# Routed sublayers: first products two tiles ahead, rows loaded eight tiles ahead, second weight matrices kept on chip

**Profiler page.** One profiled execution on the slowest core, in us unless ns is written; L12 is line 12 of the kernel. 1 busy time (PEld: TensorE's weight loads), 2 busy tenths in 40 slices (PEclk: granted clock), 3 DMA queues, 4 the chain that ended last, 5 costly groups with the idle time before them and its releaser, 6 DMA issues. The chain is left out here.

```text
span 3500.9 us, 83544 instructions
## 1 busy us (share of the span) xinstructions
PE 2821.1 (81%) x28638; PEld 1995.7 (57%) x28638; DVE 2182.9 (62%) x5986; ACT 1828.4 (52%) x3516; POOL 1835.6 (52%) x1742
## 2 busy tenths in 40 slices
PE   2989878978888699926449997996888769996994
PEld 2888755745555466614326664664444436665884
DVE  3112346568887488751458886777899767885124
ACT  0445447445555466602136665775466766662442
POOL 4652755347776455444665545664043755553436
PEclk9999988999898799955569998998999889996997
DMA  9877720200110212116511112221000011222774
GB/s 322 243 222 225 215 89 23 8 26 32 39 45 34 72 65 72 55 52 184 134 37 56 51 55 94 81 87 57 1 1 1 5 27 59 75 71 83 234 240 136
DMA packets 325163, 315.44 MB, mean 90 GB/s; under 512 B 111350, under 2 KB 244889, under 8 KB 324508
## 3 DMA queue, kind: packets, MB, share of 16 engines
q1 hardware_dynamic: 283244, 261.98, 24.4%
q0 software_dynamic: 16384, 33.59, 3.1%
q10 hardware_dynamic: 25264, 16.40, 1.6%
HBM read 167.28 MB, written 60.69 MB: 65 GB/s over the span
## 5 line engine op out<-in xcount | busy, mean ns | idle before, releaser
L936 DVE TENSOR_TENSOR moe_first_tile_y<-moe_first_out_ps,moe_first_expert_w 128x256 f32<-128x256 f32 x85 | 35.9, 422 | 274.4 <-PE moe_first_out_ps L1067 274.3
L1056 PE MATMUL moe_first_hid_ps<-moe_first_tile_xT,moe_first_expert_w 128*128 128x256 f32 x680 | 166.5, 389 | 13.3 <-ACT moe_first_hid L1118 13.3
L1870 POOL TENSOR_TENSOR causal_k_blocks<-causal_k_T,headmask 128x1024 f32<-128x1024 f32 x64 | 121.3, 1897 | 99.7 <-PE causal_scores L1480 94.0
L1067 PEld LDWEIGHTS moe_first_out_ps<-moe_first_expert_w,moe_first_hid 128*128 128x128 f32 x1360 | 167.3, 194 | 6.1 <-issue 1.4
L1870 POOL TENSOR_TENSOR alibi_k_blocks<-alibi_k_T,headmask 128x1024 f32<-128x1024 f32 x64 | 121.2, 1896 | 94.2 <-PE alibi_scores L1480 90.1
L1067 PE MATMUL moe_first_out_ps<-moe_first_expert_w,moe_first_hid 128*128 128x128 f32 x1360 | 167.7, 277 | 1.1 <-ACT moe_first_hid L1118 1.1
L794 POOL DMA_INDIRECT moe_first_token_y<-slot_y,moe_first_slots x128 | 124.2, 971 | 83.6 <-issue 64.5
L1137 POOL DMA_INDIRECT slot_x<-x_tok,moe_first_slots x128 | 124.7, 974 | 81.5 <-issue 37.1
L1870 POOL TENSOR_TENSOR full_k_blocks<-full_k_T,headmask 128x1024 f32<-128x1024 f32 x64 | 120.7, 1896 | 84.5 <-PE full_scores L1480 79.6
L1118 ACT ACTIVATE moe_first_hid<-moe_first_hid_ps,moe_first_expert_w 128x256 f32<-128x256 f32 x340 | 138.7, 471 | 40.5 <-PE moe_first_hid_ps L1056 40.4
L3163 PE MATMUL L_ffn_experts<-weights_odd,x_T 128*128 128x512 f32 x256 | 141.1, 635 | 11.1 <-ACT L_ffn_expert_out L3263 11.0
(11 more groups left out here) (568 smaller groups left out, 8819.0 us busy)
## 6 DMA issues: line engine op xcount, KB each, us to landing
moe_first_expert_w<-in_L_attn_experts SPq DMA_DIRECT2D x85, 578.0 KB
moe_last_expert_w<-in_L_ffn_experts SPq DMA_DIRECT2D x53, 578.0 KB
moe_first_tile_x<-slot_x SPq DMA_DIRECT2D x85, 128.0 KB
slot_y<-moe_first_tile_y SPq DMA_DIRECT2D x85, 128.0 KB
slot_x<-blank ACTq DMA_DIRECT2D x2, 4992.0 KB, 39.1
L_ffn_tile_x<-slot_x SPq DMA_DIRECT2D x32, 256.0 KB
slot_y<-L_ffn_tile_y SPq DMA_DIRECT2D x32, 256.0 KB
moe_last_tile_x<-slot_x SPq DMA_DIRECT2D x53, 128.0 KB
```

The lines of the kernel that those rows point to most:

```text
L936: dve.tensor_tensor(y_out[:, q, :, :], out_bank[q][:, 0:SLOT_TILE].rearrange("p (s d) -> p s d", s=SPAN), over(wall[:, j % RING, 2 * FF + ...
L1056: last = pe.matmul(hid_bank[h][:, SLOT_TILE * (b % 2):SLOT_TILE * (b % 2) + SLOT_TILE], wall[:, j % RING, 128 * b:128 * b + 128], xT[:, j ...
L1067: last = pe.matmul(out_bank[j % 2][:, D * s:D * s + D], hid[:, j % 2, b, TILE * s:TILE * s + TILE], wall[:, j % RING, FF + D * b:FF + D * ...
L1870: pool.tensor_tensor(k_blocks[:, t.p, :, :], keys.to_broadcast([128, 8, TILE]), lanes.to_broadcast([128, 8, TILE]), ALU.mult).then_inc(spr ...
```

**Old kernel.**

| what | before |
|---|---|
| time, median of 3 runs | 3498.56 us (3493.57 to 3499.24) |
| the profiled execution: time, span | 3502.62 us, 3500.9 us |
| tiles of the first routed sublayer: first weight load to last second product | 87.9 to 461.4 us |
| TensorE busy | 2821.1 us (81%) |
| VectorE busy | 2182.9 us (62%) |
| ScalarE busy | 1828.4 us (52%) |
| GpSimd busy | 1835.6 us (52%) |
| SyncE's loads of expert weights | x85 and x53, 578.0 KB each |
| SyncE's loads of slot rows and stores of tiles | x85 and x53, 128.0 KB each |
| memory traffic | 167.28 MB read, 60.69 MB written |

**Task.**

```python
x = _layernorm(x + _L0_attn_ref(x, gate_w, gate_b, w1, b1, w2, b2))   # first routed sublayer: 8 experts, top 2
...                                                                  # ten more sublayers
x = _layernorm(x + _L3_ffn_ref(x, wg, W1, b1, W2, b2))                # last routed sublayer: 8 experts, top 1, capacity

def _L3_ffn_ref(x, wg, W1, b1, W2, b2):
    capacity = int(N / E * CAPACITY_FACTOR) + 1
    logits = xf @ wg
    scores = jax.nn.softmax(logits, axis=-1)
    top1 = jnp.argmax(scores, axis=-1)
...
    h = jax.nn.gelu(jnp.einsum('ecd,edf->ecf', eb, W1) + b1[:, None, :], approximate=False)
    y = jnp.einsum('ecf,efd->ecd', h, W2) + b2[:, None, :]
...
    out_flat = jnp.where(valid[:, None], gathered, 0.0) * combine_w[:, None]
```

**Modification.** The expert array is stored in another order: first matrix, both biases, then the second matrix. Only the front (644 of 1156 columns) is loaded for each tile, with a ring of six. The second matrices of all eight experts are loaded once per routed sublayer and stay on chip; TensorE reads the tile's expert number into a register before each second product and addresses them by it. Rows are loaded eight tiles ahead (ring of ten) and transposed and copied two tiles at a time. The first product runs two tiles ahead, with two more accumulation banks (those that counted the ranks before), and a ring of three for hidden tiles; stored tiles have a ring of four.

```diff
--- before.py
+++ after.py
@@ -687,9 +687,10 @@
     def by_expert(t, k):
         return t[:, 0:E * k].rearrange("p (e k) -> p e k", k=k)
 
-    W = experts.shape[2]
+    RW = FF + FB + D
     slot_x, slot_y = dram["slot_x"], dram["slot_y"]
-    RING, XRING = 5, 3
+    RING, XRING, YRING = 6, 10, 4
+    PAIR = 2 * SLOT_TILE
     sub = Sublayer(net, name)
     gate_s = sub.load([128, E], gate_w)
     gate_b_s = sub.row(gate_b, E) if gate_b is not None else None
@@ -728,27 +729,29 @@
         behind = sb("behind", [128, NT, E])
         expert_f, expert_of = sb("expert_f", [128, NT]), sb("expert_of", [128, parts, NT], I32)
 
-        wall = sb("expert_w", [128, RING, W])
+        wall = sb("expert_w", [128, RING, RW])
+        downs = sb("expert_down", [128, E, FB * D])
         x_in = sb("tile_x", [128, XRING, SPAN, D])
-        xT = sb("tile_xT", [128, 2, SLOT_TILE])
-        hid = sb("hid", [128, 2, FB, SLOT_TILE])
-        y_out = sb("tile_y", [128, 2, SPAN, D])
-
-        hid_bank = [bank("hid0_ps"), bank("hid1_ps")]
+        xT = sb("tile_xT", [128, 2, PAIR])
+        hid = sb("hid", [128, 3, FB, SLOT_TILE])
+        y_out = sb("tile_y", [128, YRING, SPAN, D])
+
         out_bank = [bank("out0_ps"), bank("out1_ps")]
         turn_bank = bank("turn_ps")
         route_bank, rank_bank, count_bank = bank("route_ps"), bank("rank_ps"), bank("count_ps")
+        hid_bank = [[bank("hid0_ps"), bank("hid1_ps")], [rank_bank, count_bank]]
 
         routed, ranked = sem("logits_ready"), sem("counts_ready")
         steps, exp_done, fixed = sem("route_steps"), sem("exp_done"), sem("constants_set")
         planned = sem("slots_planned")
         scattered = [sem(f"rows_scattered{n}") for n in range(parts)]
         w_landed = [sem(f"expert_landed{n}") for n in range(RING)]
+        downs_landed = sem("expert_down_landed")
         x_landed = [sem(f"slot_x_landed{n}") for n in range(XRING)]
         turned, turned_copied = sem("slot_x_turned"), sem("slot_xT_copied")
         hid_ready, hid_done = sem("hid_ready"), sem("hid_done")
         out_ready, out_done = sem("out_ready"), sem("out_done")
-        y_stored = [sem("slot_y_stored_even"), sem("slot_y_stored_odd")]
+        y_stored = [sem(f"slot_y_stored{q}") for q in range(YRING)]
         gathered = [sem("token_y_landed_even"), sem("token_y_landed_odd")]
         half_summed = sem("half_summed")
 
...
@@ -965,7 +968,7 @@
                     net.load_constants(sp)
                     net.load_stream(sp, hold_for_clearing=True)
                 net.next_weights(sp)
-                own = sp.alloc_register(f"{name}_expert")
+                sp.dma_start(downs[:, :, :], experts[:, :, RW:].rearrange("e p w -> p e w")).then_inc(downs_landed, 16)
 
                 def load_expert(j):
                     if j >= RING:
@@ -975,12 +978,12 @@
                         sp.wait_ge(planned, 2 * part + 1)
                     e = sp.value_load(expert_of[0:1, part, n:n + 1], min_val=0, max_val=E - 1)
                     sp.dma_start(wall[:, j % RING:j % RING + 1, :].rearrange("p o w -> p (o w)"),
-                                 experts[bass.ds(e, 1), :, :].rearrange("o p w -> p (o w)"))\
+                                 experts[bass.ds(e, 1), :, 0:RW].rearrange("o p w -> p (o w)"))\
                         .then_inc(w_landed[j % RING], 16)
 
                 def load_slots(j):
                     if j >= XRING:
-                        sp.wait_ge(turned, j - XRING + 1)
+                        sp.wait_ge(turned, (j - XRING) // 2 + 1)
                     part, n = tile_of[j]
                     if n == 0:
                         sp.wait_ge(scattered[part], 16 * top * sizes[part])
@@ -991,18 +994,18 @@
                     part, n = tile_of[j]
                     sp.wait_ge(out_done, j + 1)
                     sp.dma_start(slot_y[part][SLOT_TILE * n:SLOT_TILE * n + SLOT_TILE, :]
-                                 .rearrange("(s p) d -> p s d", p=128), y_out[:, j % 2, :, :])\
-                        .then_inc(y_stored[j % 2], 16)
-
-                for j in range(4):
+                                 .rearrange("(s p) d -> p s d", p=128), y_out[:, j % YRING, :, :])\
+                        .then_inc(y_stored[j % YRING], 16)
+
+                for j in range(5):
                     load_expert(j)
-                for j in range(3):
+                for j in range(8):
                     load_slots(j)
                 for j in range(J):
-                    if j + 3 < J:
-                        load_slots(j + 3)
-                    if j + 4 < J:
-                        load_expert(j + 4)
+                    if j + 8 < J:
+                        load_slots(j + 8)
+                    if j + 5 < J:
+                        load_expert(j + 5)
                     store_slots(j)
                     if j - 2 in after_tile:
                         tail.store(sp, after_tile[j - 2])
@@ -1037,48 +1040,64 @@
                     pe.matmul(count_bank[:, 0:n], net.ones[:, :], m, start=True, stop=True)\
                         .then_inc(ranked, 1)
 
-                def turn(j):
-                    pe.wait_ge(x_landed[j % XRING], 16 * (j // XRING + 1))
-                    if j >= 1:
-                        pe.wait_ge(turned_copied, j)
-                    for s in range(SPAN):
-                        last = pe.transpose(turn_bank[:, TILE * s:TILE * s + TILE],
-                                            x_in[:, j % XRING, s, :], net.ident[:, :])
+                def turn(m):
+                    if m >= 1:
+                        pe.wait_ge(turned_copied, m)
+                    for j in range(2 * m, min(2 * m + 2, J)):
+                        pe.wait_ge(x_landed[j % XRING], 16 * (j // XRING + 1))
+                        for s in range(SPAN):
+                            at = SLOT_TILE * (j % 2) + TILE * s
+                            last = pe.transpose(turn_bank[:, at:at + TILE], x_in[:, j % XRING, s, :], net.ident[:, :])
                     last.then_inc(turned, 1)
 
                 def hidden(j):
                     pe.wait_ge(w_landed[j % RING], 16 * (j // RING + 1))
-                    pe.wait_ge(turned_copied, j + 1)
+                    pe.wait_ge(turned_copied, j // 2 + 1)
+                    if j == 1:
+                        pe.wait_ge(steps, n_steps["rank", parts - 1])
+                    columns = slice(SLOT_TILE * (j % 2), SLOT_TILE * (j % 2) + SLOT_TILE)
                     for h in range(2):
-                        if j:
-                            pe.wait_ge(hid_done, FB * (j - 1) + 2 * h + 2)
+                        if j >= 2:
+                            pe.wait_ge(hid_done, FB * (j - 2) + 2 * h + 2)
                         for b in (2 * h, 2 * h + 1):
-                            last = pe.matmul(hid_bank[h][:, SLOT_TILE * (b % 2):SLOT_TILE * (b % 2) + SLOT_TILE],
-                                             wall[:, j % RING, 128 * b:128 * b + 128], xT[:, j % 2, :], start=True, stop=True)
+                            last = pe.matmul(hid_bank[j % 2][h][:, SLOT_TILE * (b % 2):SLOT_TILE * (b % 2) + SLOT_TILE],
+                                             wall[:, j % RING, 128 * b:128 * b + 128], xT[:, j // 2 % 2, columns],
+                                             start=True, stop=True)
                         last.then_inc(hid_ready, 1)
 
+                def expert_of_tile(j):
+                    part, n = tile_of[j]
+                    if n == 0:
+                        pe.wait_ge(planned, 2 * part + 1)
+                    return pe.value_load(expert_of[0:1, part, n:n + 1], min_val=0, max_val=E - 1)
+
                 def output(j):
+                    if j == 0:
+                        pe.wait_ge(downs_landed, 16)
+                    e = expert_of_tile(j)
                     if j >= 2:
                         pe.wait_ge(out_done, j - 1)
                     for s in range(SPAN):
                         for b in range(FB):
                             if s == 0:
                                 pe.wait_ge(hid_done, FB * j + b + 1)
-                            last = pe.matmul(out_bank[j % 2][:, D * s:D * s + D], hid[:, j % 2, b, TILE * s:TILE * s + TILE],
-                                             wall[:, j % RING, FF + D * b:FF + D * b + D], start=(b == 0), stop=(b == FB - 1))
+                            last = pe.matmul(out_bank[j % 2][:, D * s:D * s + D], hid[:, j % 3, b, TILE * s:TILE * s + TILE],
+                                             downs[:, bass.ds(e, 1), D * b:D * b + D].rearrange("p o d -> p (o d)"),
+                                             start=(b == 0), stop=(b == FB - 1))
                     last.then_inc(out_ready, 1)
 
                 for part in range(parts):
                     route(part)
                     count(part)
                 turn(0)
+                hidden(0)
+                hidden(1)
                 turn(1)
-                hidden(0)
                 for j in range(J):
```

(60 more changed lines are left out.)

**Estimate beforehand.** TensorE was taken to bound both routed sublayers; of 44.6 us removable idle time, losses of 5, 3 and 8 us left about 28: 3498.6 - 28 = 3470 us, range 3435 to 3550 us.

**Effect.** Change in run time: +0.47%.

The changed kernel takes 3513.72 us (median of 10 runs, 3504.27 to 3519.05) against 3495.61 us (11 runs, 3488.01 to 3501.95) of the kernel before beside it: ratio 1.0047, 95% interval 1.0033 to 1.006. It is slower by 16 to 18 us (0.47% by the ratio, 18.1 us between the medians), where 28 us of gain were forecast.

What follows compares the result with a forecast made beforehand.

Steps and rivals of the forecast that it cites:

- 28 us of gain: Whole kernel: removable TensorE idle time less the expected losses, about 28 us, taking 3498.6 to 3470 us.
- an exposed register read: TensorE, per tile: queue fails to cover the read; all 138 tiles paying gives about 3580 us, half exposed 3525 us.
- TensorE bounds the routed sublayers between their part starts: Both routed sublayers: TensorE busy 83.93 of 88 us between 262 and 350 us, so fewer weight bytes alone gain nothing.
- 3.96 us: Routed sublayers, 262 to 350 us: TensorE's time per tile, from 578 matmuls taken as 22.2 tiles of 26.
- Up to 44.6 us of idle time can be removed, and the look-ahead takes most of it: TensorE, whole kernel: removable waits 13.8 + 17.5 + 13.3 us; deeper row loads and earlier first products take most.
- the waits it named: TensorE: slot rows, 34.7 us in the first routed sublayer and 24.0 in the last; GELU, 13.3 us.
- SyncE blocks before a part until its scatters have landed: SyncE, up to eight tiles before a part: expert loads and stores queue behind it; 5 us in the last sublayer.
- another 8 us for part starts and closing gathers: Part starts and GpSimd's closing gathers: about 8 us more of the gain lost.
- The register read is covered by the first product before it, or else costs up to 0.79 us a tile: TensorE, per tile: a 1.89 us first product should cover the read if the queue holds enough matmuls.
- The forecast's strongest way to slower: TensorE: uncovered register read on 138 tiles, up to 109 us in all, less 28 gained: about 3580 us.
- The 2.1 MB of second matrices cost about 3 us at the start: Kernel start: this load joins the crowded start while the first tiles' own loads shrink; about 3 us.
- The closing gathers stay: Kernel end: the closing gathers on GpSimd are as long as before.

**Why the prediction was wrong.**

**The main cause.** The change made TensorE need the rows of a new part of the tokens 4 to 5 tiles before that part instead of 2, and SyncE ask for them 8 tiles before instead of 3, but left GpSimd's scatters, which make those rows, where they were. So all four starts of a second or third part stall. SyncE stands still there for 71.2 us where it stood for 1.7 before, and TensorE waits 16.36 + 1.44, 6.00, 5.74 + 1.46 and 14.95 us there, 45.95 us in all, and the matmuls behind each wait run slow. With the second part's scatters begun at once and the first part's chunks finished up to six tiles earlier, so that the third part's scatters come earlier too, the changed kernel takes 3459.01 us, ratio 0.9887 to the kernel before, and none of these waits is left. The same edit in the kernel before gives 5 to 6 us only. The measured 3513.72 us lies inside the forecast's range of 3435 to 3550 us, but on the slower side, which was kept for an exposed register read; that it fell inside is luck.

Point by point:

- **TensorE bounds the routed sublayers between their part starts: right, but the time of a tile was too high.** The prediction divided a window's matmuls by 26 and got 3.96 us. The window also held waits and the transposes of finished chunks. A tile without a wait takes 3.73 us before and after alike (271.58 to 275.31 before, two tiles in 7.47 us after). The change makes no tile shorter, as was said; the 3.96 us were not a term of the sum.
- **Up to 44.6 us of idle time can be removed, and the look-ahead takes most of it: right for the waits it named.** The waits for GELU are gone and the short waits for rows too. With the earlier scatters in both kernels the new order gains 34 us, so the term was about right. Not counted was that TensorE waits longer for the normalising of finished chunks, whose transposes stand in its order: 15.5 us in 7 waits after, 10.4 us in 6 before, in the first sublayer. In the last sublayer, tiles 1 to 41 took 4.10 us each before (3240.4 to 3408.62); without stalls 41 tiles would take 153 us after. They took 181.2 (3242.6 to 3423.84); the three waits there, 5.74 + 1.46 + 14.95, are 22.2 us of the other 28.
- **SyncE blocks before a part until its scatters have landed, an estimated 5 us, with a share of another 8 us for part starts and closing gathers: this is the step that failed.** The mechanism was named and priced far too low: 13 us at most in the sum, against 45.95 us of idle TensorE. The 5 us were for the last sublayer and for SyncE's queue alone. Both sublayers have two such starts. TensorE's order needs the rows early as well: with SyncE's requests alone moved back to five tiles ahead, the kernel took 3497.94 us, some 16 us less, but TensorE's stall of 16.3 us at the first of these starts stayed. And the sum held no date of the last scatter. Before, the last one was issued at 165.36 and SyncE's load went out at 169.92, 0.46 us after SyncE came to it, held for 0.4 us by that scatter: no slack at all for a need that moved 3 to 5 tiles, 11 to 19 us, earlier. The scatters even moved later, since they wait for the first finished tile, and two first products more are made ahead of it.
- **The slow clock behind each stall was not in the sum.** In the window from 160 to 175 us TensorE does 0.52 us of work at a granted clock of 0.51, and the first product after it takes 3.78 us instead of 1.89. The Trainium skill, "TensorE: Matmul & The Clock Gate", section "Part 1: The HAM clock gate", says that the clock follows how busy the array has recently been and that its gate passes either half of the clock's pulses or all; the trace agrees (0.51, and twice the time).
- **The register read is covered by the first product before it, or else costs up to 0.79 us a tile: covered is right.** The read itself takes 0.30 us (median of 85) in TensorE's sequencer. No second product of a steady tile has idle time before it, and a kernel that reads no register, with whole experts in the ring, took 3524.42 us, more than the changed kernel's 3513.72. The forecast's strongest way to slower was therefore the wrong one: the time ended on its side, by another mechanism.
- **The 2.1 MB of second matrices cost about 3 us at the start: the size was close, the reason mostly another.** The first second product came 4.6 us later. Without that load, with whole experts loaded for each tile, it still came 3.5 us later (91.6 against 88.1 us): it stands behind more first products and transposes than before.
- **The closing gathers stay: right, and they passed the delay on.** Tile 41 came 15.2 us later, and from it to the end 2.5 us fewer were needed. With 2.3 us of the delay there already at the sublayer's first second product, the span grew by 10.4 us in that stretch.

In the first sublayer the short waits that are gone just paid for the two stalls (370.6 us against 373.3), and in the last one they did not.

**What to carry to other kernels.**

When a consumer's look-ahead is deepened, read from the trace when the producer's last item is ready and compare it with the new date of need, at every border where look-ahead crosses from one batch into the next; a steady-state sum does not show it. An in-order queue that waits there holds back everything behind it, here weight loads and stores of tiles that were ready. Move the producer by as many steps as the consumer: here the consumer's move alone cost 16 to 18 us, the producer's alone gained 5 to 6 us, and both together gained 39 us.

**What was not expected of the hardware and the schedule.**

- A register read from on-chip memory and matmuls whose weights are addressed by it cost TensorE nothing that shows: the read takes 0.30 us in its sequencer, a second product's 16 instructions take 1.95 us either way, and no idle time stands before them.
- GpSimd's scatter of 128 rows has a fixed pace, 0.96 us and 0.30 us between two (1.10 to 1.19 us for one right behind a computation), 64 of them 81 us, whether TensorE works beside it or stands still. So the start date of a part's scatters, and not TensorE's speed, sets its end: begun without waiting for a finished tile, the last one was issued at 151.20 instead of 169.98 us. Its landing is not as fixed: SyncE, which waited for it, issued its load 2.30 us behind the last scatter after (169.98 to 172.28) and 4.56 us behind it before (165.36 to 169.92). From 160 to 175 us the DMA engines were busy for 0.20 of the time after and 0.81 before; whether that is the reason was not tested.
- SyncE may stand still for 4.9 us with eight tiles of rows and five of weights loaded ahead, and TensorE shows no idle time. Whether earlier scatters or earlier finished chunks gave more of the 55 us was not separated.
